# Four-layer graph stack: score weights folded first with the query bias as a column, and weights of layers 2 and 3 prepared one turn later

## The diff under test

It does four things. `Wkey`, `Wq` and `bq` are loaded ahead of `xT`; `bkey` is loaded after them and has a semaphore of its own. `bq` lies as a 257th column beside `Wq`, so that `c` comes out of the same four matmuls as `qk`; the four matmuls for `qk_col` stand after `v` of graph 0. Twelve matmuls of a constant by itself, whose result nobody reads, stand ahead of the first fold on TensorE. `fold_layer2`, `layer2_folded`, `layer2_split`, `layer2_weights` and `layer3_weights` move from turn 0 to turn 1, and `layer2_operands` moves behind `stats0` of turn 0.

```diff
-        st_wq, st_wk = R2[:, 0:2, :], R2[:, 2:4, :]
+        st_wk = E1[:, :, :]
+        st_wqb = R2[:, :, :].rearrange("p t n -> p (t n)")[:, 0:DT * DY].rearrange("p (k n) -> p k n", n=DY)
+        st_wq, bq_col = st_wqb[:, :, 0:D], st_wqb[:, :, D]
...
-        mm_qk, mm_c = bank(3, 0), ps[3][:, 1, 0:DT]
+        mm_qkc = ps[3][:, :, 0:D + 1]
+        mm_qk, mm_c = mm_qkc[:, :, 0:D], mm_qkc[:, :, D]
...
+            weights(ld_score, (st_wk, tiles(A["Wkey"])), (st_wq, tiles(A["Wq"])), (bq_col, column(A["bq"], DT)))
             load("xT", xT, ld_xT, 0)
-            weights(ld_score, (st_wk, tiles(A["Wkey"])), (bq_col, column(A["bq"], DT)), (bk_col, column(A["bkey"], DT)))
             weights(ld_value, (st_vT, tiles(A["WvT"])))
-            weights(ld_qk, (st_wq, tiles(A["Wq"])))
+            weights(ld_qk, (bk_col, column(A["bkey"], DT)))
...
@@ ScalarE, tick
                 if k == 0:
-                    act.wait_ge(p_done, 4)
+                    act.wait_ge(p_done, 2)
                 run(v_hi_step, 0)
...
+                if k == 0:
+                    act.wait_ge(p_done, 4)
                 run(t_hi, 0)
...
@@ VectorE, before the turns
-            dve.wait_ge(ld_score, 16 * 3)
+            dve.wait_ge(ld_value, 16)
+            split(v_hi[:, :, 0:D], v_lo[:, :, 0:D], st_vT)
+            dve.wait_ge(ld_qk, 16)
             dve.wait_ge(p_const, 1)
             repeat(rep_bk, bk_col, DT).then_inc(p_rep, 1)
             dve.wait_ge(p_mm, 1)
             step(dve.tensor_copy(v_hi[:, :, D], mm_c))
-            dve.tensor_tensor(v_lo[:, :, D], mm_c, v_hi[:, :, D].bitcast(F32), ALU.subtract)
-            dve.wait_ge(ld_value, 16)
-            split(v_hi[:, :, 0:D], v_lo[:, :, 0:D], st_vT).then_inc(p_done, 1)
+            dve.tensor_tensor(v_lo[:, :, D], mm_c, v_hi[:, :, D].bitcast(F32), ALU.subtract).then_inc(p_done, 1)
+            step(dve.tensor_copy(qk_hi[:, :, :], mm_qk))
             dve.wait_ge(p_mm, 2)
-            dve.tensor_copy(qk_col[:, :], mm_qk_col).then_inc(p_done, 1)
-            split(qk_hi[:, :, :], qk_lo[:, :, :], mm_qk).then_inc(p_done, 1)
-            dve.wait_ge(p_mm, 3)
             dve.tensor_copy(bqbk[:, :], mm_bqbk).then_inc(p_done, 1)
+            dve.tensor_tensor(qk_lo[:, :, :], mm_qk, qk_hi[:, :, :].bitcast(F32), ALU.subtract).then_inc(p_done, 1)
...
+            dve.wait_ge(p_mm, 3)
+            dve.tensor_copy(qk_col[:, :], mm_qk_col).then_inc(p_done, 1)
             dve.wait_ge(p_done, 4)
...
@@ VectorE, tick
                 run(y2_lo, 1)
+                if k == 1:
+                    layer2_folded()
+                    layer2_split()
                 run(t_lo, 0)
...
                 run(w1, 1)
+                if k == 1:
+                    layer2_weights()
                 if k == 0:
                     layer1_folded()
-                if k == 0:
-                    layer2_operands()
                 run(z0, 0)
                 run(stats0, 0)
                 if k == 0:
-                    layer2_folded()
-                    layer2_split()
-                    layer2_weights()
-                    layer3_weights()
+                    layer2_operands()
                 run(sqs, 2)
                 run(h1, 1)
+                if k == 1:
+                    layer3_weights()
                 run(dinv, 0)
...
@@ TensorE, before the turns
+            pe.wait_ge(p_const, 1)
+            for _ in range(12):
+                pe.matmul(ps[3][:, 1, 0:P], ones[:, :], ones[:, :], start=True, stop=True)
             pe.wait_ge(ld_score, 16 * 3)
             for d in range(DT):
-                last = plain(mm_c[:, d:d + 1], lambda k: st_wk[:, k, tl(d)], lambda k: bq_col[:, k:k + 1], DT)
-            last.then_inc(p_mm, 1)
-            pe.wait_ge(ld_qk, 16)
-            for d in range(DT):
-                plain(mm_qk[:, d], lambda k: st_wk[:, k, tl(d)], lambda k: st_wq[:, k, :], DT)
-            for d in range(DT):
-                last = plain(mm_qk_col[:, d:d + 1], lambda k: st_wq[:, k, tl(d)], lambda k: bk_col[:, k:k + 1], DT)
+                last = plain(mm_qkc[:, d, :], lambda k: st_wk[:, k, tl(d)], lambda k: st_wqb[:, k, 0:D + 1], DT)
             last.then_inc(p_mm, 1)
             pe.wait_ge(p_rep, 1)
             plain(mm_bqbk, lambda k: rep_bk[:, k, :], lambda k: bq_col[:, k:k + 1], DT).then_inc(p_mm, 1)
+
+            def fold_query():
+                pe.wait_ge(ld_qk, 16)
+                for d in range(DT):
+                    last = plain(mm_qk_col[:, d:d + 1], lambda k: st_wq[:, k, tl(d)], lambda k: bk_col[:, k:k + 1], DT)
+                last.then_inc(p_mm, 1)
...
@@ TensorE, tick
                 run(v, 0)
+                if k == 0:
+                    fold_query()
                 if k == 1:
                     pe.wait_ge(p_done, 5)
                 run(y2, 1)
                 run(ag, 4)
                 run(siT, 1)
+                if k == 1:
+                    fold_layer2()
                 run(uT, 2)
...
                 run(pv, 0)
-                if k == 0:
-                    fold_layer2()
```

More of the change, by code:

```diff
@@ L229, in build_graph_stack @@
         mm_w2b, mm_w2_sum = bank(2, 0)[:, 1], bank(3, 1)[:, 1]
-        bq_col, bk_col = cols[:, 0:2], cols[:, 2:4]
+        bk_col = cols[:, 2:4]
         awj_col, awi_col = cols[:, 4:6], cols[:, 6:8]
@@ L1036, in plain, with busy @@
                 return last
+            def busy(out, count):
+                for _ in range(count):
+                    pe.matmul(out, qk_hi[:, 0, 0:P], v_hi[:, 0, 0:D], start=True, stop=True)
+            pe.wait_ge(p_const, 1)
+            for _ in range(12):
+                pe.matmul(ps[3][:, 1, 0:P], ones[:, :], ones[:, :], start=True, stop=True)
             pe.wait_ge(ld_score, 16 * 3)
             for d in range(DT):
-                last = plain(mm_c[:, d:d + 1], lambda k: st_wk[:, k, tl(d)], lambda k: bq_col[:, k:k + 1], DT)
-            last.then_inc(p_mm, 1)
-            pe.wait_ge(ld_qk, 16)
-            for d in range(DT):
-                plain(mm_qk[:, d], lambda k: st_wk[:, k, tl(d)], lambda k: st_wq[:, k, :], DT)
-            for d in range(DT):
-                last = plain(mm_qk_col[:, d:d + 1], lambda k: st_wq[:, k, tl(d)], lambda k: bk_col[:, k:k + 1], DT)
+                last = plain(mm_qkc[:, d, :], lambda k: st_wk[:, k, tl(d)], lambda k: st_wqb[:, k, 0:D + 1], DT)
             last.then_inc(p_mm, 1)
```

## The computation

```python
# layer 0: attention with the adjacency as a factor
q = x @ Wq.T + bq;  k = x @ Wkey.T + bkey;  v = x @ Wv.T + bv
w = adj * exp(q @ k.T);  x = LN(x + (w / w.sum(-1)) @ v)
# layer 1: additive attention T, three terms in X, T X, T T X
Xw = x @ Wv1 + bv1;  e = leaky_relu(sj + si + ab)        # sj, si = Xw @ aw
T = A * exp(e) / sum;  x = LN(x + relu(sum_k (T^k x) @ Wk[k] + bk[k]))
# layer 2: two hypergraph convolutions through G = H Binv H^T, H = (adj != 0)
h = LN(relu(Dinv G (x @ W1.T) + b1)) * gamma + beta
x = LN(x + Dinv G (h @ W2.T) + b2 + x)
# layer 3: mean over neighbours
x = LN(x + relu([x, adj @ x / deg] @ W3.T))
```

## Baseline

| quantity | value |
|---|---|
| time, median of 3 | 993.7 us (993.33 to 997.63) |
| profiled execution, its own time | 995.82 us |
| span of the profile | 994.0 us |
| TensorE matmul busy | 940.9 us (95%) |
| VectorE / ScalarE / GpSimd busy | 788.1 / 700.7 / 676.9 us |
| mean granted TensorE clock | 0.979 of full speed |
| float32 matmuls by line 1035, first 50 us | 60 matmul records |
| issue to landing of 1 KB to 2 KB columns in the first 30 us | 2.6 to 4.9 us |
| issue to landing of b2 and bv, 128 KB broadcasts | 4.7 us |

### Its profile

How to read it: one execution, slowest core, us unless ns; L and a number is a source line. 1 busy time by engine, 2 the same in 40 slices (tenths; PEclk the granted TensorE clock), 3 DMA queues, 4 the chain that set the end, 5 groups by cost and what they waited for, 6 DMA issues and landing times.

```text
span 994.0 us, 20477 instructions
## 1 busy us (share of the span) xinstructions
PE 940.9 (95%) x6968; PEld 896.6 (90%) x6968; DVE 788.1 (79%) x2967; ACT 700.7 (70%) x1447; POOL 676.9 (68%) x713
## 2 busy tenths in 40 slices
PE   6679999999999999999999999999999999999973
PEld 5568999999999999999999999999999999999862
DVE  3656788888888888888888888888888888888753
ACT  2256678777777787777777877777778777777631
POOL 1245787777777877777778777777777777777641
PEclk9799999999999999999999999999999999999996
DMA  8111111121221111222221112222211022110000
GB/s 248 33 43 54 54 44 42 45 65 65 65 64 58 50 51 36 65 64 65 65 65 44 53 35 65 65 64 65 65 44 58 30 65 86 54 34 22 22 11 22
DMA packets 59096, 55.72 MB, mean 56 GB/s; under 512 B 6384, under 2 KB 58608, under 8 KB 58992
## 3 DMA queue, kind: packets, MB, share of 16 engines
q1 hardware_dynamic: 58992, 54.42, 17.8%
HBM read 46.02 MB, written 8.39 MB: 55 GB/s over the span
## 4 chain that ended last, share of the span: by engine, by line
PE 91%; DVE 4%; ACT 2%; POOL 1%; issue 1%; DMA 0%; SPq 0%; ACTq 0%; POOLq 0%; DVEq 0%
PE ps L1022 45%; PE ps L1029 23%; PE ps L1011 13%; PE ps L1126 3%; PE ps L1112 1%; PE ps L1107 1%; PE ps L1035 1%; PE ps L1213 1%; PE ps L1120 1%; PE ps L1153 1%; POOL RL L330 0%; DMA cols<-in_bkey 0%; DVE sm L738 0%; DVE wk_lo L704 0%; DVE Y L753 0%
## 5 line engine op out<-in xcount | busy, mean ns | idle before, releaser
L334 POOL TENSOR_TENSOR sm<-sm,minus_half 128x2 f32<-128x2 f32 x128 | 100.6, 786 | 113.3 <-DVE sm L749 111.9
L1022 PE MATMUL ps<-Y,RB 128*128 128x258 f32 x768 | 112.0, 289 | 7.9 <-DVE Y L753 4.6
L437 ACT ACTIVATE X<-Z,sm 128x256 f32<-128x256 f32 x192 | 104.5, 596 | 16.5 <-DVE Z L955 10.5
L1022 PEld LDWEIGHTS ps<-Y,RB 128*128 128x128 f32 x768 | 99.5, 192 | 9.1 <-DVE Y L753 5.2
L738 DVE BATCH_NORM_STATS2 sm<-Z 128x6 f32<-128x256 f32 x256 | 95.8, 416 | 2.3
L330 POOL TENSOR_TENSOR RB<-E,RB 128x512 fp32r<-128x512 f32 x64 | 82.8, 1294 | 6.4 <-ACT RB L432 6.2
L1011 PE MATMUL ps<-wk_hi,RA 128*128 128x512 f32 x256 | 85.6, 396 | 0.2 <-DVE Y L753 0.2
L330 POOL TENSOR_TENSOR RL<-R,RH 128x1024 fp32r<-128x1024 f32 x32 | 76.7, 2396 | 3.0 <-ACT RH L432 3.0
L432 ACT ACTIVATE Y<-ps 128x512 fp32r<-128x512 f32 x96 | 57.4, 598 | 26.2 <-DVE K L848 26.2
L1022 PE MATMUL ps<-RA,RB 128*128 128x256 f32 x512 | 71.6, 282 | 4.3 <-ACT RB L465 3.1
L330 POOL TENSOR_TENSOR RB<-U,RB 128x512 fp32r<-128x512 f32 x32 | 41.6, 1301 | 49.3 <-ACT RB L432 49.3
(11 more groups left out here) (196 smaller groups left out, 3261.5 us busy)
## 6 DMA issues: line engine op xcount, KB each, us to landing
A<-in_adjT SPq DMA_DIRECT2D x96, 256.0 KB, 3.2
xT<-in_xT SPq DMA_DIRECT2D x32, 256.0 KB, 2.7
x<-in_x SPq DMA_DIRECT2D x32, 256.0 KB, 3.1
out_x<-O SPq DMA_DIRECT2D x32, 256.0 KB, 2.2
st_w<-in_W2T SPq DMA_DIRECT2D x1, 512.0 KB, 5.8
st_w<-in_W1T SPq DMA_DIRECT2D x1, 512.0 KB, 6.0
R<-in_bk SPq DMA_DIRECT2D x1, 384.0 KB, 6.0
R<-in_Wkey SPq DMA_DIRECT2D x1, 256.0 KB, 2.9
```

The source lines that it names most:

```text
L334: pool.tensor_tensor(rstd(l, g), veps(l, g), minus_half[:, :], ALU.pow).then_inc(s["rs" + l], 1)
L437: last = act.activation(dst[:, t, :], src[:, t, :], ACT.Identity, bias=nbias(l, g)[:, t:t + 1], scale=rstd(l, g)[:, t:t + 1])
L1022: pe.matmul(out, lhs(i, k, a), rhs(i, k, b), start=(i % per_bank == 0 and k == 0 and m == 0), stop=False)
```

## Expected

TensorE was taken as full from about 100 us, so only the filling could gain. Start (3.2) and end of turn 0 (8.8) give 12 us; less 6.7 in turn 1, plus 1, net 6.3: 987.4 us, range 982 to 992.

## Measured

About level: a run takes 0.45% less time than it did.

| | before | after |
|---|---|---|
| median | 995.54 us (14 executions, 993.03 to 999.15) | 991.74 us (14 executions, 989.94 to 992.99) |
| ratio after / before | | 0.9955, 95% interval 0.9939 to 0.9970 |
| profiled execution, its own time | 995.82 us | 991.83 us |
| span of the profile | 994.0 us | 990.0 us |

A forecast was written before the change was run, and what follows sets the result against it.

The forecast's parts named there:

- the case with the chance of 0.33: The whole kernel: its time stays within 0.5% of the time before, chance 0.33.
- A microsecond won in the filling reaches the end whole.: Filling of the pipeline: TensorE is full from about 100 us, so a microsecond won earlier should reach the end whole.
- The start: Start of turn 0: first value product from 13.62 to about 9 us, gain 4.5; ScalarE's layer 2 split lets 3.2 through.
- the estimated 20.2: Start of turn 0: last load for ScalarE's layer 2 split, issued at 15.53 us, lands some 4.7 us later, at 20.2.
- The end of turn 0: End of turn 0: only the layer 2 operands, 2.6 us, stay ahead of the transposes, which come 8.8 us sooner.
- Turn 1: Turn 1: the moved fold and splits delay the layer 1 product and later VectorE steps; 6.7 us given back.
- The delay of the layer 1 product: Turn 1: fold and splits ahead of the low part of graph 1's score operand delay this product by about 4.3 us.
- 2.4 forecast: Turn 1: two more splits of 1.2 us each lie in front of later steps on VectorE's chain.
- Less idling should spare some half-clock matmuls, about 1 us.: TensorE: less idling should spare some matmuls at half clock, a gain of about 1 us.
- the net of the second half: Moving the weights: 8.8 us won at the end of turn 0, 6.7 given back in turn 1, about 1 spared.
- All three terms: Moving the weights: 8.8 us sooner in turn 0, 6.7 us given back, about 1 us from fewer half-clock matmuls.
- The likeliest case: The whole kernel: faster by over 0.5%, chance 0.60, at 987.4 us.

## Afterwards

### Why the forecast had the direction and the range, and erred in what each half is worth

The kernel went from 995.54 to 991.74 us, a ratio of 0.9955 (0.9939 to 0.9970). **The cause is the new start**: with the early loads, the bias column inside the score fold, the constant matmuls and the fold of `qk_col` behind the value product, and nothing else changed, the kernel took 991.22 us against 994.76 before, a ratio of 0.9956 (0.9937 to 0.9974). Moving the layer 2 and 3 weights into turn 1, by itself, made 995.02 us of 994.76, a ratio of 1.0009 (0.9990 to 1.0027): nothing. Part of the difference of the medians is that 19 of 66 executions of the kernel before lie at 997.37 us or more, and none of 68 with the new start; without those the start alone is worth 2.5 us (991.22 against 993.73) and the whole change 1.8. What makes that group is open.

The forecast was 987.4 us, in a range of 982 to 992, and held a gain of over 0.5% for the likeliest (0.60). The ratio shows 0.45%, with an interval on both sides of that line, so the case with the chance of 0.33 is the nearer one.

- **"A microsecond won in the filling reaches the end whole."** Held as far as the emptying: from turn 2 to turn 32 each of the eight profiled kernels took 847.9 us, within 0.03. The emptying behind it differed by up to 2.0 us, with the same code.
- **The start: the first value product 4.5 us sooner, of which 3.2 get through, since ScalarE must first split a layer 2 weight and waits for its load.** The size is near the medians: that product moved from 13.62 to 9.63 us, and the start alone is worth 3.5 us. That is in part luck, since the path was another. Before, the chain did not pass through that split; from 20.90 to 30.27 us it ran through VectorE's splits and operands. With the start alone the score product starts 4.7 us sooner and the wait for the load is there (3.26 us), but 4.4 us still arrive at the end of turn 0 and 4.7 in turn 2. In the kernel with the whole change the chain does pass through the load. It landed at 22.84 us and not at the estimated 20.2, since it was issued 0.8 us later and took 6.5 us in place of 4.7 (why it took longer is not shown); ScalarE waited 1.28 us for it. There the half clock took more than the load: the score products of graph 0, from 13.89 us to ScalarE's exponentials, took 6.9 us where before they took 4.3, and the product with the probabilities came 1.2 us sooner. With the split put behind the probabilities the kernel took 990.94 us, ratio 0.9970 (0.9958 to 0.9983), which shows no gain over the change as it is, so that the load caps the gain is not shown.
- **The end of turn 0: 8.8 us sooner.** It was 7.7: with the move alone the transposes that end turn 0 start at 35.48 us in place of 43.19. About 1.0 us of the difference is one scaling operation on VectorE that took 1.35 us in place of 0.34 beside an addition on GpSimd. The Trainium skill, "SBUF — State Buffer", in its section "SBUF: two separate sides", says that GpSimd and a VectorE operation in a two-port mode, or with two inputs in SBUF, share a pair of ports as an exclusive lock, which the one that starts first holds for its whole instruction. The trace agrees in the times: the long operation started 0.17 us behind GpSimd's and ended 0.15 us after it. That it ran in such a mode no run here shows.
- **Turn 1: 6.7 us given back.** It was 7.5: with the move alone the stretch from those transposes to layer 1's small transpose in turn 2 took 38.0 us against 30.5. The delay of the layer 1 product was right: 4.3 us forecast; from layer 1's small transpose in turn 1 to that product it took 9.33 against 5.05 us, or 4.3 more. The rest was 3.2 us for 2.4 forecast, 0.8 more. In it the layer 1 product itself, 2.82 us before, ran partly at half clock behind the fold and took 4.07, which the forecast did not have.
- **"Less idling should spare some half-clock matmuls, about 1 us."** Wrong. Granted clock by windows of 10 us, 10 to 40 us: before 1.00, 0.87, 0.79 (the first of these reads too high: the value product there was at half clock by the spacing of its matmuls, 0.215 us); after 0.56, 0.67, 0.58. The value product of graph 0 gained the full clock, but others lost it. In the kernel after, the score products of graph 0 (13.9 to 20.5 us), the Gram matrix (from 28.85 us) and the value product of graph 1 ran at the half level; with the weights moved alone the Gram matrix (2.06 us for 1.30 before) and the matmuls up to 40.5 us did.

The step that failed is thus the net of the second half: the sum had 8.8 - 6.7 + 1 = 3.1 us for moving the weights, and the runs show 7.7 - 7.5 = 0.2 us in the profile and none in the median. All three terms missed to the same side. Without them the forecast would have read 3.2 us, against 3.8 between the medians. The likeliest case, 987.4 us, was 4.3 us too low: 2.5 us of that is the gain (6.3 for 3.8), and 1.8 us is the time before, put at 993.7 us from 3 executions where 14 have the median 995.54.

Two things that the change brings along were tested in the kernel after. Taking out the constant matmuls left the ratio where it was: 989.89 us, 0.9954 (0.9937 to 0.9971). They halve the time of the score fold (1.90 against 3.79 us), but then TensorE waits 1.87 us for the bias column `bkey`, which VectorE repeats only after it has split the value weights (it does so from 8.64 us on, where the load had landed by 6.8). And in turn 1 about half of what the weight work costs is its place: with the fold of layer 2 put behind the product t = qk x^T of graph 1, and its splits behind the low half of t, the kernel took 988.28 us, ratio 0.9933 (0.9912 to 0.9953), and the way from layer 1's small transpose in turn 1 to the one in turn 2 took 27.9 us in place of 31.2, where before it took 24.1. What stays open is how the 3.5 us of the start divide among the order of loads, the column and the late fold of `qk_col`. With the column's fold apart again and no constants the kernel took 992.46 us, 0.9973 (0.9961 to 0.9985), which points to a part of it for the column but is not clear of the noise.

### What to carry to other kernels

Work moved out of a filling pipeline's first turn into its second is not free there: the second turn is still a chain, and the work must stand where its engine already waits (here the fold on TensorE behind a product whose result the other engines are still splitting), not ahead of the operand that the chain needs next. Test the two halves of such a change apart; here one was worth all of it. And where the effect is a few microseconds, compare many executions and look at how they are spread, since a single one can mislead: the profiled execution without the constant matmuls took 993.93 us, 4.0 over its median, and 19 of 66 executions of the kernel before form a group some 4 us above the rest.

### What the runs showed of the hardware

The clock of a filling pipeline is not the same from one execution to the next. The kernel after ran the first score product of graph 0 at half clock (its first two matmuls took 0.77 us), the kernel with the new start alone, whose code is the same up to there, at full clock (0.47 us), and the score fold took 1.90 us behind constant matmuls and 3.79 us without. The early full clock did not last: TensorE was busy from 1.06 to 7.29 us, idle until 9.16, and at full clock in the value product up to 11.3 us. The fold of `qk_col` behind it, from 11.15 us, took 1.67 us where the new start alone had 0.95, and the score products from 13.89 us on ran at half.

The column of the granted clock can read 1.00 where the matmuls are plainly at the lower of the two levels. Without the constants the page has nearly full clock in the first three slices, and the window from 10 to 20 us has 1.00 (second block, third number from the end),

```profile
PEclk9989999999999999999999999999999999999996
```

```profile
10.00:20.00 10.00, 7.94 (x36) 7.59 (x37) 3.04 (x25) 2.05 (x6) 1.22 (x1) 1.00 1.02 287
```

while 258-column matmuls start 0.215 us apart there, against 0.12 us at full clock in after (timelines, the first of each pair without the constants, then after):

```profile
11.00 0.42 PE L1030 MATMUL ps<-v_lo,RA 128*128 128x258 f32 x1
11.22 0.42 PE L1030 MATMUL ps<-v_hi,RA 128*128 128x258 f32 x1
```

```profile
10.20 0.28 PE L1030 MATMUL ps<-v_hi,RA 128*128 128x258 f32 x1
10.31 0.28 PE L1030 MATMUL ps<-v_lo,RA 128*128 128x258 f32 x1
```

The spacing, 258 columns in 0.215 us, is that of 1.2 GHz. The kernel before has it too: its value product from 13.98 us on is spaced 0.215 us, in a window that reads 1.00. The Trainium skill, "TensorE: Matmul & The Clock Gate", section "Seeing it yourself", warns that clock events in traces on this chip have been seen to be unreliable, and these rows agree: read the clock from the spacing of equal matmuls.

VectorE's operations can take two to four times as long beside one of GpSimd: the scaling of 256 columns took 1.35 us for 0.34, and the subtraction of 512 columns in the split of the value weights 1.63 us for 0.69.
